# A graph network kernel: the weighted terms of an edge are summed by one tensor_reduce in the second and last layer

## The edit

In `expanded_sums`, which makes the second layer (`hats`, 4 terms) and the last one (8 terms), the two or three adds that halve the number of terms go, with their buffers `half` and `fourth` and their semaphore. One `tensor_reduce` reads `product` with the terms as innermost axis and writes `message`. `product` has one buffer, so the multiplication now also waits for the reduce of the unit before.

```diff
@@ -1923,8 +1923,6 @@
         along = s.sb("along", [P, PAIRS_PER, PAIR * TURN, D])
         recs = s.sb("recs", [P, UNITS, UNIT, WORDS])
         product = s.sb("product", [P, UNIT, v_wide, D])
-        half = s.sb("half", [P, UNIT, v_wide // 2, D])
-        fourth = half if hats else s.sb("fourth", [P, UNIT, 2, D])
         message = s.sb("message", [P, 2, UNIT, D])
         active = s.sb("active", [P, 2, UNIT, D]) if silu_scale is not None else message
         a_hot = s.sb("a_hot", [P, 2, UNIT, 8])
@@ -1956,14 +1954,13 @@
         (y_in, starts_in, y_out, blocks_ready, firsts_ready, expanded, begun, gate, loading, last_in) = (
             s.sem(n) for n in ("y_in", "starts_in", "y_out", "blocks_ready", "firsts_ready",
                                "expanded", "begun", "gate", "loading", "last_in"))
-        (zeroed, weights_in, zed, flips, copied, made, times, added, summed, activated, set_up, farther, hatted, mid,
+        (zeroed, weights_in, zed, flips, copied, made, times, summed, activated, set_up, farther, hatted, mid,
          ready, taken) = (s.sem(n) for n in (
-             "zeroed", "weights_in", "zed", "unit_flips", "unit_copied", "made", "times", "added", "summed", "activated", "set_up",
+             "zeroed", "weights_in", "zed", "unit_flips", "unit_copied", "made", "times", "summed", "activated", "set_up",
              "farther", "hatted", "mid", "ready", "taken"))
         block = s.block()
         places = filled[0:G_TURNS * PLACES, :].rearrange("(t p c) d -> t p (c d)", p=P, c=TURN)
         records = grouped[0:TRASH, :].rearrange("(t p c) w -> t p (c w)", p=P, c=TURN)
-        adds = 1 if hats else 2
 
         @block.sync
         def _(sp):
@@ -2194,6 +2191,8 @@
                     else:
                         dve.wait_ge(recs_in[j], it * 32 + 32)
                         co = recs[:, j, :, ATTR8:ATTR8 + 8]
+                    if not (first and j == 0):
+                        dve.wait_ge(summed, u)
                     dve.tensor_tensor(product[:], y.rearrange("p (t v d) -> p t v d", v=v_wide, d=D),
                                       co.unsqueeze(3).to_broadcast([P, UNIT, v_wide, D]), ALU.mult).then_inc(times, 1)
                     if not first or j >= 2:
@@ -2204,14 +2203,7 @@
                     dve.tensor_scalar(b_val[:, j % 2], G.minus_b[:, bass.ds(u * UNIT, UNIT)], -1.0, None, ALU.mult
                                       ).then_inc(mid, 1)
                     dve.wait_ge(times, u + 1)
-                    dve.tensor_tensor(half[:], product[:, :, 0:v_wide // 2, :], product[:, :, v_wide // 2:v_wide, :],
-                                      ALU.add).then_inc(added, 1)
-                    dve.wait_ge(added, u * adds + 1)
-                    if not hats:
-                        dve.tensor_tensor(fourth[:], half[:, :, 0:2, :], half[:, :, 2:4, :], ALU.add
-                                          ).then_inc(added, 1)
-                        dve.wait_ge(added, u * adds + 2)
-                    dve.tensor_tensor(message[:, j % 2], fourth[:, :, 0, :], fourth[:, :, 1, :], ALU.add
+                    dve.tensor_reduce(message[:, j % 2], product[:].rearrange("p t v d -> p t d v"), AX.X, ALU.add
                                       ).then_inc(summed, 1)
                     if not (first and j == 0):
                         scatter(u - 1, (j - 1) % UNITS, first)
```

## What the kernel has to compute

```python
# second layer ("conv"): bx, by are hat functions of the edge's two attributes, 4 values each
t = (bx[:, :, None] * by[:, None, :]).reshape(-1, 16)
for k in range(16):
    msg = msg + t[:, k, None] * (x_j @ w_flat[k])
out = jax.ops.segment_sum(msg, row, num_segments=N_NODES)
...
# last layer ("message"): 8 attributes per edge
m = jnp.einsum('ei,ej,ijh->eh', x_j, edge_attr_e3nn, W_msg_tp) * norm_msg_tp
m = jax.nn.silu(m)
m = m @ W_msg_lin * norm_lin
agg = jax.ops.segment_sum(m, row, num_segments=n_nodes)
```

## The kernel as it stood

| | before |
|---|---|
| time, median of 3 runs (lowest to highest) | 21774.93 us (21763.58 to 21779.27) |
| time of the profiled execution | 21774.23 us |
| its span | 21772.4 us |
| VectorE busy | 11750.9 us (54%) |
| TensorE matmuls busy | 11658.1 us (54%) |
| ScalarE busy | 9235.0 us (42%) |
| GpSimd busy | 13810.8 us (63%) |
| messages of the second layer, first to last | 8869.8 to 10939.9 us |
| messages of the last layer, first to last | 19342.1 to 21570.2 us |

### Its profile

How to read it: one execution, slowest core, us unless ns; L and a number is a source line. 1 busy time by engine, 2 the same in 40 slices (tenths; PEclk the granted TensorE clock), 3 DMA queues, 4 the chain that set the end, 5 groups by cost and what they waited for, 6 DMA issues and landing times. The chain is left out here.

```text
span 21772.4 us, 259855 instructions
## 1 busy us (share of the span) xinstructions
PE 11658.1 (54%) x59049; PEld 10347.6 (48%) x59056; DVE 11750.9 (54%) x33843; ACT 9235.0 (42%) x20116; POOL 13810.8 (63%) x12827
## 2 busy tenths in 40 slices
PE   0189779999999999899810000000000000049997
PEld 0189768788788788788710000000000000049996
DVE  5755568788788787799822222221111111159997
ACT  1000079999999999688710000000000000037775
POOL 1388667477577577444457777776777777754440
PEclk9555589999999999899955555555555555579998
DMA  7411211011011011111111111111111111111110
GB/s 208 101 37 40 59 46 24 21 25 24 21 25 24 22 24 23 33 30 30 26 36 16 17 16 16 17 16 23 13 13 13 13 13 13 13 24 27 28 27 17
DMA packets 1309761, 662.08 MB, mean 30 GB/s; under 512 B 871552, under 2 KB 1283584, under 8 KB 1301792
## 3 DMA queue, kind: packets, MB, share of 16 engines
q1 hardware_dynamic: 760928, 451.12, 8.1%
q0 software_dynamic: 412448, 162.57, 5.7%
q10 hardware_dynamic: 136224, 46.82, 1.1%
HBM read 411.17 MB, written 248.30 MB: 30 GB/s over the span
## 5 line engine op out<-in xcount | busy, mean ns | idle before, releaser
L854 POOL DMA_INDIRECT relate_picked<-L_rows,relate_staged x6250 | 5940.9, 951 | 1972.4 <-issue 1904.3
L1717 PE MATMUL powers_sums<-powers_b_hot,powers_spread 128*128 128x256 f32 x26400 | 5736.4, 380 | 179.5 <-DVE powers_b_hot L1698 179.5
L1717 PEld LDWEIGHTS powers_sums<-powers_b_hot,powers_spread 128*128 128x128 f32 x26400 | 4984.5, 190 | 933.4 <-issue 252.1
L1800 POOL DMA_INDIRECT filled<-powers_by_b,powers_at_start x2912 | 3460.6, 1188 | 1718.8 <-issue 819.2
L771 PE MATMUL relate_sums_last_rows<-ident,relate_sums_last 128*16 128x128 f32 x2 | 0.8, 382 | 7861.2 <-DVEq L893 7861.2
L771 PEld LDWEIGHTS relate_sums_last_rows<-ident,relate_sums_last 128*16 128x16 f32 x2 | 0.2, 90 | 7861.6 <-DVEq L893 7861.6
L878 DVE TENSOR_TENSOR relate_message<-relate_picked,l_late_weight 128x400 f32<-128x400 f32 x250 | 147.9, 592 | 6495.7 <-DMA relate_picked<-L_rows,relate_staged 6495.7
L1706 ACT ACTIVATE powers_away<-wide,powers_minus_b 128x256 f32<-128x256 f32 x7920 | 3420.3, 497 | 118.1 <-ACT powers_minus_b L1869 49.4
L1695 DVE TENSOR_TENSOR powers_spread<-powers_a_hot,powers_message 128x640 f32<-128x640 f32 x2640 | 2165.6, 820 | 903.5 <-PE powers_sums L1717 866.9
L1712 ACT ACTIVATE powers_b_hot<-powers_away,ones 128x768 f32<-128x768 f32 x2640 | 2404.8, 920 | 153.0 <-PE powers_sums L1717 153.0
L2366 ACT COPY typed_rows<-typed_product 128x512 f32<-128x512 f32 (+1 forms) x56 | 27.7, 535 | 4137.5 <-PE typed_product L2353 4120.9
(11 more groups left out here) (429 smaller groups left out, 17866.6 us busy)
## 6 DMA issues: line engine op xcount, KB each, us to landing
powers_given<-filled SPq DMA_DIRECT2D x528, 200.0 KB
relate_picked<-L_rows,relate_staged POOLq DMA_INDIRECT x6250
sums<-relate_running SPq DMA_DIRECT2D x250, 200.0 KB
filled<-powers_by_b,powers_at_start POOLq DMA_INDIRECT x2912
grouped<-order_blanks POOLq DMA_DIRECT2D x20, 1320.0 KB, 44.0
filled<-order_blanks SPq DMA_DIRECT2D x20, 1320.0 KB
held_recs<-grouped SPq DMA_DIRECT2D x132, 200.0 KB
conv_given<-filled SPq DMA_DIRECT2D x132, 200.0 KB
```

Source lines behind the costliest of these rows:

```text
L854: pool.indirect_dma_start(picked[:, k, j, :], None, table, bass.IndirectOffsetOnAxis(staged[:, k, j:j + 1], 0)).then_inc(gathered[k], 16)
L1717: mm = pe.matmul(gathering.sums[:, bass.ds(group * WINDOW, WINDOW)], spread[:, j].rearrange("p a d -> p (a d)"), b_hot[:, j, :], start=Fal ...
L1800: pool.indirect_dma_start(filled, bass.IndirectOffsetOnAxis(at_start[0:n, k, a, i:i + 1], 0), g.by_b[0:n, k, a * D:(a + 1) * D], None).the ...
```

## Expected

The prediction took VectorE to bound the second layer and TensorE the last. Losses of 124 us and 66 us, together about 190 us, gave 21,965 us, with a range from 21,870 to 22,050 us.

## Timing with the edit

The edit cost 1.7% of the run time.

The changed kernel takes 22130.17 us (median of 8 runs, 22098.95 to 22140.93) against 21761.3 us for the kernel before (8 runs, 21754.05 to 21779.27). The ratio is 1.0166, with a 95% interval of 1.0155 to 1.0177. By the medians it is 369 us slower, in the forecast direction and beyond the forecast range.

The account below looks back on a forecast made before the run.

Parts of the forecast that it names:

- The reduce's rate: Both layers: one reduce with terms 16 floats apart runs at 1.67 ns an element, 1.22 us in conv, 2.29 in the last.
- The second layer, a loss of 124 us: Second layer (conv), bounded by VectorE: the reduce loses 0.375 us a unit over 330 units, 124 us.
- 0.20 us a unit, 66 us: Last layer, bounded by TensorE: VectorE's stream grows 0.58 us a unit, 0.38 us absorbed, leaving 66 us.
- The new wait: Ahead of the product: it waits for a reduce long finished, and costs nothing.
- The rival: Both layers: size, not spacing, slows the large reduce; new ones take 0.82 and 1.48 us, kernel 21,766 us; within 0.2%: 10%.

## Review

### Why the prediction was wrong in size

**The main cause.** The change cost 369 us, in three parts. Two of them are VectorE's own time, and the largest comes from GpSimd. GpSimd lays the node rows down in edge order with indirect DMAs (the scatter) while the layer runs, and VectorE needs these rows somewhat later.

(1) A reduce whose terms lie 16 floats apart is slower than the adds that it replaces; in the second layer, where VectorE sets the pace, this cost 116 us when done there alone. (2) In the last layer the slower stream cost 56 us, seen in the length of that layer when the reduce was kept and the scatter had four DMAs in flight in place of two. (3) In the last layer the reduce also lengthened GpSimd's scatter instructions, from 1093 to 1560 ns, until the scatter lost its lead and VectorE stood idle 184 us for rows. With the four in flight these waits vanished and the kernel fell by 195 us, from 22130 to 21935 us. The three make 116 + 56 + 184 = 356 of the 369 us.

What lengthened the scatter instructions is the spaced reduce together with what VectorE does directly behind it: with the same reduce moved behind the making of `spread` and `b_hot` they took 1072 ns, and the kernel 21950 us.

**The reduce's rate: right.** The prediction took 1.67 ns an element from the kernel's only large reduce with that spacing, and forecast 1.22 and 2.29 us; they last 1.24 and 2.33 us. With the terms laid side by side the reduces took 0.81 and 1.48 us, so it is the spacing. The Trainium skill ("SBUF — State Buffer", section "Door 1: The DMA port swizzle") says that an access that crosses to a new 16-byte line pays a penalty; both this and the slower spaced product (1318 ns against 815) agree.

**The second layer, a loss of 124 us because VectorE sets the pace there: right.** With the reduce in that layer alone the kernel lost 116 us (interval 76 to 148 us, from the ratio of 1.0035 to 1.0068). VectorE, busy 494.91 of 500 us before, had no idle time to absorb it.

**The last layer, "0.20 us a unit, 66 us": the step that failed.** The forecast took the growth of VectorE's stream, 0.58 us a unit, less the 0.38 us a unit that VectorE had waited for TensorE. As a cost of VectorE's stream against TensorE's that came near: 56 us once the scatter kept ahead. (Not each product had waited, as the prediction says, but 136 of 330, for 123.8 us in all; as a sum it could still be absorbed.) What the step left out, and so put at nothing, is the third engine. The prediction weighed VectorE against TensorE and never asked how far ahead the scatter ran. The trace of before had the number: the last scatter started at 21296.0 us, only 274 us ahead of the last message, in a layer of 2228 us. Not all of that lead can be lost: it was still 121.6 us in the changed kernel, and 119.6 us in one whose scatter was slower yet, so I estimate the part that could go at about 150 us. The scatter's run grew from 2002 to 2406 us. The trace did not show that the scatter instructions would lengthen by 43%; that was not to be read from the rows. The last layer's term measured 253 us in the profiles, not 66.

**The new wait, of the multiplication for the reduce of the unit before, costs nothing: right.** In the changed kernel's last layer the multiplication waited 10.2 us in all, and that for TensorE.

**The rival, that the large reduce is slow by its size, so that the new ones run at the rate of neighbouring elements:** it did not happen. The trace of before could have ruled it out, by an instruction of the same size on the same tile that reads neighbouring elements, and takes 1.05 ns an element:

```profile
L2466 DVE TENSOR_TENSOR l_V<-l_V,l_R 128x25088 f32<-128x25088 f32 x1 | 26.3, 26292 | 7.2 <-PEq L93 7.2
```

The layout that gives the new reduces the rate of neighbouring elements moved the price to the multiplication that writes the terms, and the kernel took 21921 us.

### What to carry to other kernels

Before a chain of adds is replaced by one reduce, look at how far apart its terms lie: at 16 floats the two reduces took 1237 ns for 640 elements and 2329 ns for 1280, side by side 811 and 1476 ns, and here turning the layout only handed the price to the writer (1318 and 2471 ns against 815 and 1472). When one engine's stream is changed, compare it with every engine that feeds or shares the stage, GpSimd's scatter too, and note the lead it has: here it was 274 us, of which about 150 could be lost, and it went unnoticed. Where such a lead was lost, more transfers in flight (21935 us) or another order on VectorE (21950 us) brought it back, though neither kernel beat the adds (21761 us).

### What the runs showed of the hardware

A GpSimd indirect DMA that in the median takes 0.97 us took about 3 us when it started just behind a spaced reduce of VectorE, ahead of the run of instructions that makes `spread` and `b_hot`. Of the indirect DMAs in the changed kernel's last layer from 19600 to 21200 us, the 129 that started 4.0 to 4.5 us after the start of such a multiplication lasted 3.1 us in the mean. Two thirds of them ended 0.92 us after the next multiplication into `product` began; most of the others ended before it, among the scans that copy node rows along to their edges. The 82 that started 2.75 to 3.0 us after it, inside the reduce, lasted 0.97 us (computed, like the figures below, from the trace's start times and durations). With neighbouring terms, the 67 that started 4.0 to 4.5 us after the multiplication, again just behind the reduce, lasted 1.27 us. With the adds, one of them done twice, 94 started at that place, just behind the last add, and lasted 1.29 us; but 34 that started 1.75 to 2.25 us after the multiplication, early in the run of adds, lasted 2.04 us.

The run behind the spaced reduce is of instructions with two SBUF inputs (`spread`, the scans) and tensor_scalar (`b_hot`); the multiplication at whose start most of the long ones end reads PSUM and one SBUF tile. The Trainium skill ("SBUF — State Buffer", section "Who interferes with whom") says that a VectorE instruction with two SBUF inputs contends with a GpSimd instruction that reads SBUF, and that a tensor_reduce never contends on this chip. The traces agree with both: indirect DMAs inside a reduce take 0.97 us, and those that start early in the run of adds 2.04 us, and each add has two SBUF inputs. With `b_hot` made by two-input instructions the scatter instructions took 1836 ns in the mean, against 1560. Why the run of `spread` and `b_hot` lets an indirect DMA through within about 1.3 us when adds or a reduce of neighbours stand ahead of it (1.29 and 1.27 us), and not when the spaced reduce does (3.1 us), stays open. That the order matters is shown: with the spaced reduce moved behind that run, the scatter instructions took 1072 ns.
